# One copy of the scan carries per unit instead of four, idle matmuls moved, and all chains merged anew

## The edit

The copy of `carry1` stands behind the four scans of a unit and copies four columns in one instruction; its semaphore counts one per unit. A scan waits for the carry at j = 0 only. Whoever overwrites `drive` or the set's buffers waits for the one count of the whole unit. The matmuls of zeros are placed anew, from 66 to 72 in all, and the order strings and the bank plan are new.

```diff
-AWAKE = {('A', 0, 'T', 0): 1, ('A', 0, 'qkv', 0): 2, ('H', 0, 0, 0, 'g'): 30, ('B', 2, 'dt', 0, 1): 9,
-         ('B', 3, 'dtp', 0, 0): 1, ('B', 5, 'h112', 0, 0): 2, ('H', 1, 1, 3, 'cw'): 1}
+AWAKE = {('A', 0, 'T', 0): 1, ('A', 0, 'qkv', 0): 2, ('H', 0, 0, 0, 'g'): 30, ('B', 2, 'dt', 0, 0): 5,
+         ('B', 3, 'pj', 0, 0): 4, ('B', 3, 'dtp', 0, 0): 3, ('B', 3, 'dt', 0, 0): 7}
...
-        scan_ok, carry1_ok = both("scan_ok", CT), both("carry1_ok", CT)
+        scan_ok, carry1_ok = both("scan_ok", CT), both("carry1_ok", 1)
...
                 engine.wait_ge(mine_y_ok[s].sem, mine_y_ok[s].at(OWNED_BEFORE[u], n))
-            else:
-                engine.wait_ge(carry1_ok[s].sem, carry1_ok[s].at(unit(u)[0], n))
+            engine.wait_ge(carry1_ok[s].sem, carry1_ok[s].at(unit(u)[0], 1))
...
                         dve.wait_ge(drive_ok[s].sem, drive_ok[s].at(c, j + 1))
-                        if u:
-                            dve.wait_ge(carry1_ok[1 - s].sem, carry1_ok[1 - s].at((u - 1) // SETS, j + 1))
+                        if u and j == 0:
+                            dve.wait_ge(carry1_ok[1 - s].sem, carry1_ok[1 - s].at((u - 1) // SETS, 1))
                         dve.tensor_tensor_scan(f, pj[s][:, j, HIST:HIST + n], f, carry1[:, j:j + 1], ALU.mult,
                                                ALU.add).then_inc(scan_ok[s].sem, 1)
                         yield
-                        dve.wait_ge(scan_ok[s].sem, scan_ok[s].at(c, j + 1))
-                        dve.tensor_copy(carry1[:, j:j + 1], f[:, n - 1:n]).then_inc(carry1_ok[s].sem, 1)
                         if u in OWNED:
+                            dve.wait_ge(scan_ok[s].sem, scan_ok[s].at(c, j + 1))
...
                             ins.then_inc(mine_y_ok[s].sem, 1)
-                        yield
+                            yield
+                    dve.wait_ge(scan_ok[s].sem, scan_ok[s].at(c, CT))
+                    dve.tensor_copy(carry1[:], drive[:, :, n - 1]).then_inc(carry1_ok[s].sem, 1)
+                    yield
```

More of the change, by code:

```diff
@@ L141 @@
 ORDER = {
[L142 to L146, removed]
-           "HHHHHHHHHHHHHHHHHHHHHHHHHHHHHHH"),
@@ L148 @@
[L148 to L158, removed]
@@ L159 @@
-    "POOL": ("BAAABBAAAHAHABHBHHBHHHBALHHHBAAHHHHAAHBLBBRLHBBHHRHRHBHAHHBAHBHLAHHHHLHHLAARBBAAHRHHRHBHBHHHHLHHHHHH"
-           "HRTLTTTLTRRHHHHHHHHHHHTTHTTHTHTHHHHHHHHHHHHHHT"),
-    "SP": "BAWWWWWWWALWWBWWWABLLRWWWLLRRARRLBRLLLLRRRLRRLLRRLLRRTT",
-}
[L163 to L166, removed]
@@ L169 @@
-AWAKE = {('A', 0, 'T', 0): 1, ('A', 0, 'qkv', 0): 2, ('H', 0, 0, 0, 'g'): 30, ('B', 2, 'dt', 0, 1): 9,
-         ('B', 3, 'dtp', 0, 0): 1, ('B', 5, 'h112', 0, 0): 2, ('H', 1, 1, 3, 'cw'): 1}
+    "PE": ("BAAAAABAAAABBBBBBBHHHHHAHHAAAHHAHAAHAAHHHHHHHHHHHHHHHHHBHHBHHBHHHHBHHBHBHHHHHHHHLHLBLBBLHHAHHHHHHHHH"
+           "HAAAAAAHALHALHHHHLLHHHHBHHBBHBLBLHBLBBBLHHRRLRHHHHRHRHRLHHRRHHHHLHHHHHHRHRHRRRHHHHHHHHHHHHHHHHHHRHHH"
+           "HLLHLRHHLHLLHLHHHLLAHHHAHHHAAABAAAABBBBBLBLBBLRRRRLLHHHHHRRHRHHHRHRHHHLHHHHHHLHRHRRHHHHHRHHHRHHHHHHH"
+           "HHHHRHRHHHHLHLHLHHHHLHHHHHHHTHHHHTHHHHTLTTTLTLTLTTTTTRRRRLLTTLRLRLHRHRHTHHHHHHHHRRTRRHHHHLHHRHHHLHHH"
+           "HHHHHHHRHHHHHHHHHHHHHHRHHHHHHHHHTHHTHTTHTHTTTHHTTTTHHHHHTHTHHHHHHHHHHHHHHHHTHHHHHHTHHHHHHHHHHHHHHHHH"
+           "HHHHHHHHHHHHHHHHHHHHHHHHHHHHHHH"),
@@ new lines @@
+    "ACT": ("BAWBWAWAWAWWAABBAWAWWBAABWAABBHWHHAWWHAWHAHBBAAHBAHHBHHHHHHHBAWABAHHWHWLHHBAHHWAHLBLBWBHHHAWHHWHHBAA"
+           "BHBLWALBBAHWWHBHWLHWABLLBRLLBBHALRLBABALLRHLLHLLRHHRLLLHBHBRLHHHHARHLBLLRRRRRRHBHHRAHRHRHHRHRLRHRRHH"
+           "LRLRRHRLHLHHHALAABAABRBALABBLARABLARLLHLLLLHRHLRHLHLHHLHLLRBLHLLBBHHBRRHHRRHLRHRHRRRHHRRRHHRRRLHRRHH"
+           "LHRHLRHHHHHHHTTTTTLTTLRTTTLRRTLTRLRLLLHLLHHRTHLHTLLLHHLRRRHLLRLRHRRLHRHRRRHHRHLRHLRLRHHHHRRRHHRHHTTH"
+           "TTTHTTTTTHHHTTHHHHHHHTHHHHTHHHHHHHHHHHHHHHHH"),
@@ new lines @@
+    "DVE": ("BAWWBAWWWWWAAAAAAAAWBWBWBBAHWABBWHBHBWWAHWAAHAAHHBHAWBAAWLLLHLHWLHWHWHLLLLLLALBLBLLBLBBHWAHBBWBHLLLW"
+           "RRLRALLBHRLWABHLWWWAWLHARAALABBALRLRLRRLRLRLRLRLRRLRRLRLBHBRBBLBRHLRRLBHRLRLHHLLLRLRLLRRLRHLLHRRLRLL"
+           "RRHLHRRRLBLRRHRAHLLLLLLRLLRLLRRLLRRRLRRRHLRRRHLLLLLALLRRRRRLBRRAARAAAAAALBLRBRLRRBRLRRLRRRLRLRHRLBLR"
+           "LLHHLRRLRRRBLHHRRLBBRLBLLLLHLLRHRLRRLRHRLRRRRRHRLLRLLLLRLRHLHRRRRHLRLLRLRHRLRLLHLLRLLHRHRLRLTTRRRTTL"
+           "RTTLRLLTLTTTLRTRRRRTRTRRRRRRRTTRLLLLRRTRTTHLRTHTRLTTTTLTTTTLTTLHLLLLRHRLHHRHLRRLRRRHRHRRRHHHLLHRLLRL"
+           "HHLLHLHRRRRRRRHRHRRRRHTTHTTHHTTTTTHHTTTTTTTTHHRTTTHTHTTTHTTTTTTTTTTHHHHHHHHHHHHHHHHHHHHTTTT"),
@@ new lines @@
+    "POOL": ("BAAABBAAAHAHABHBHHBHHHBALHHHBAAHHHHAAHBLBBRLHBBHHRHRHAHBHAHBBHHLHHAHHLHHLAARBBAAHRHHRHBHBHHHHLHHHHHH"
+           "HRTLTTTLTRRHHHHHHHHHHHTHTTTHTHTHHHHHHHHHHHHHHT"),
+    "SP": "BAWWWWWWWBAWWLWRWAWLLWBWWLLLRRABRRLLRLLLRRRRLLRRRLLRRTT",
+}
+BANKS = ("2345672324574632574326535764325764325745374374374376257623576667426743276753753452437675267435276"
+         "2762437625437624537264537236465246573253467464265732567363726435627462365732657324675263473754732"
+         "5432653246523465723467263247543627543567462754632572572575472654732654763542765234627345267345274"
+         "62342425762734652734652734652734")
```

## The program it belongs to

```python
conv = silu(causal_conv(hidden @ in_proj_w.T, conv_w) + conv_b)
X = conv.reshape(B, L, NHEADS, HEADDIM)
dt = softplus(einsum('blhp,hp->blh', X, dt_w) + dt_b)
decay = exp(dt[..., None] * -exp(A_log))
drive = dt[..., None] * Bp * X
s = decay_t * s + drive_t          # over all 2048 tokens, s carried from token to token
y = Cp * s + Dp * X
...
out = (y * gate) @ out_proj_w.T
```

## Baseline

| what | before |
|---|---|
| time, median of 3 runs | 351.31 us (350.0 to 352.46) |
| the profiled execution's own time | 351.46 us |
| its span, slowest core (core 4) | 348.9 us |
| spans of the 8 cores | 345.3 to 348.9 us |
| TensorE busy | 322.6 us (92%) |
| VectorE busy | 299.7 us (86%) |
| ScalarE busy | 270.6 us (78%) |
| GpSimd busy | 136.8 us (39%) |
| chain that ended last | TensorE 46%, VectorE 18%, ScalarE 14%, DMA 8%, issue 8% |
| 200 to 210 us: TensorE and VectorE busy, granted clock | 7.59 and 9.55 us, 1.00 |
| 210 to 220 us: the same | 8.04 and 8.83 us, 0.66 |
| 230 to 240 us: the same | 6.67 and 8.83 us, 1.00 |
| matmuls of zeros | 66, of which 20 at the start |

### One profiled run, no edit

One profiled execution on the slowest core, in us unless ns is written; L12 is line 12 of the kernel. 1 busy time (PEld: TensorE's weight loads), 2 busy tenths in 40 slices (PEclk: granted clock), 3 DMA queues, 4 the chain that ended last, 5 costly groups with the idle time before them and its releaser, 6 DMA issues.

```text
span 348.9 us, 7059 instructions; the slowest of 8 cores (345.3 to 348.9 us)
## 1 busy us (share of the span) xinstructions
PE 322.6 (92%) x2480; PEld 225.4 (65%) x2482; DVE 299.7 (86%) x805; ACT 270.6 (78%) x521; POOL 136.8 (39%) x176
## 2 busy tenths in 40 slices
PE   8897999999999999999999886978988999999984
PEld 3655878885776575566866543555856766566971
DVE  5889988898999769889899998798988989697763
ACT  4889979999989987884489567888654999895462
POOL 2225574638223583523523424111372323225234
PEclk9999999999999999999999996999999999999999
DMA  7993076743120060200140014001011010000010
GB/s 160 295 325 101 3 187 186 147 128 105 30 62 0 17 165 3 51 12 0 33 90 2 0 34 89 1 0 32 2 25 36 6 28 0 3 0 2 4 45 17
DMA packets 24955, 21.17 MB, mean 61 GB/s; under 512 B 17832, under 2 KB 23464, under 8 KB 24408
## 3 DMA queue, kind: packets, MB, share of 16 engines
q1 hardware_dynamic: 24920, 20.72, 23.3%
HBM read 15.99 MB, written 0.52 MB: 47 GB/s over the span
## 4 chain that ended last, share of the span: by engine, by line
PE 46%; DVE 18%; ACT 14%; DMA 8%; issue 8%; POOL 4%; SPq 1%; POOLq 0%; ACTq 0%; DVEq 0%
PE bank L720 9%; PE bank L713 9%; PE bank L714 9%; PE bank L715 9%; PE bank L725 6%; DMA X<-in_wpack_dram 6%; DVE X L1548 4%; ACT L1053 3%; DMA xTl<-X 3%; DVE drive L1593 2%; ACT Wh L1061 2%; DVE sg L1501 1%; ACT hTh L1155 1%; DVE drive L1587 1%; DVE kqv L1462 1%
## 5 line engine op out<-in xcount | busy, mean ns | idle before, releaser
L1715 POOL TENSOR_TENSOR hTl<-sg,hTh 128x256 f16<-128x256 f32 (+5 forms) x76 | 63.1, 832 | 125.9 <-ACT hTh L1155 125.5
L1053 ACT ACT_TABLE_LOAD x46 | 59.0, 1283 | 0.8
L713 PE MATMUL bank<-yTh,Wh 128*128 128x256 f16 (+1 forms) x180 | 56.1, 312 | 0.4 <-ACT sg L1146 0.3
L715 PE MATMUL bank<-yTh,Wl 128*128 128x256 f16 (+1 forms) x180 | 56.0, 311 | 0.0
L714 PE MATMUL bank<-yTl,Wh 128*128 128x256 f16 (+1 forms) x180 | 56.0, 311 | 0.0
L720 PE MATMUL bank<-Wh,hTh 128*128 128x256 f16 (+1 forms) x184 | 44.4, 273 | 1.9 <-ACT hTh L1155 1.7
L1548 DVE SCALAR_TENSOR_TENSOR X<-pj,sm,X 128x256 f32<-128x256 f32 (+1 forms) x72 | 43.0, 603 | 2.4 <-ACT X L1216 1.8
L720 PE MATMUL bank<-Wl,hTh 128*128 128x256 f16 (+1 forms) x184 | 44.3, 272 | 0.0
L1146 ACT ACTIVATE sg<-bank 128x256 f32<-128x256 f32 (+5 forms) x76 | 32.3, 425 | 15.3 <-POOL hTl L1715 8.7
L1501 DVE SCALAR_TENSOR_TENSOR sg<-bank,sg 128x256 f32<-128x256 f32 (+5 forms) x76 | 35.4, 471 | 8.8 <-ACT sg L1146 3.9
L1155 ACT ACTIVATE hTh<-sg 128x256 f16<-128x256 f32 (+5 forms) x76 | 34.5, 455 | 8.2 <-DVE sg L1510 5.0
(11 more groups left out here) (207 smaller groups left out, 862.9 us busy)
## 6 DMA issues: line engine op xcount, KB each, us to landing
xa<-in_x_dram SPq DMA_DIRECT2D x8, 256.0 KB, 7.6
mine_y<-in_wpack_dram SPq DMA_DIRECT2D x2, 1024.0 KB, 10.7
pj<-in_wpack_dram SPq DMA_DIRECT2D x1, 1024.0 KB, 9.6
X<-in_wpack_dram SPq DMA_DIRECT2D x1, 1024.0 KB, 13.2
tok<-in_x_dram SPq DMA_DIRECT2D x4, 256.0 KB, 4.9
tok<-in_x_dram SPq DMA_DIRECT2D x2, 512.0 KB, 6.4
drive<-in_wpack_dram SPq DMA_DIRECT2D x1, 1014.0 KB, 15.9
pj<-in_wpack_dram SPq DMA_DIRECT2D x1, 896.0 KB, 10.0
```

The costliest lines, as they stand in the source:

```text
L713: pe.matmul(dst, lhs[0], rhs[0], start=first, stop=False, skip_group_check=True)
L715: return pe.matmul(dst, lhs[1], rhs[0], start=False, stop=last, skip_group_check=True)
L1053: act.preload_act_table_set(functions)
L1715: pool.tensor_tensor(hTl[0:m, n % HR, 0:cols], sg_of(which, u, i)[0][0:m], hTh[0:m, n % HR, 0:cols], ALU.subtract).then_inc(h_lo, 1)
```

## Forecast, written ahead of the run

Between 180 and 260 us a loop through VectorE, ScalarE and the token transfers bounds the kernel, TensorE waiting on it. Zeros -0.3, clock -2.0, copies -0.8 and merge 0 sum to -3.1 us: 348.2 us, between 344.8 and 352.2.

## Timing with the edit

The kernel now needs 1.4% more time.

The changed kernel took 355.29 us, the median of 4 executions (354.07 to 357.98). The kernel before took 350.65 us in the same comparison (349.71 to 352.46). The ratio is 1.014, with a 95% interval of 1.010 to 1.0179: the kernel became slower, by 1.4%. The forecast was 348.2 us in a range of 344.8 to 352.2.

What follows compares the result with a forecast made beforehand.

Steps and rivals of the forecast that it cites:

- Nine matmuls of zeros off the path: TensorE, core 4: nine zero matmuls (2.14 us) leave the path; a later transfer eats most, leaving 0.3 us won.
- The clock is probably kept on more cores: Core 4 from 213.20 to about 219.05 us runs at half clock; keeping full clock wins 2.0 of 2.9 us.
- Fewer carry copies: VectorE's carry copies: 3.5 us in 24 become 1.2 in six; not all on the path, 0.8 of 2.3 us won.
- The new merge: The change's new order of instructions: may cost or gain a little, counted as 0.
- The strongest way to the other side: A ScalarE or VectorE instruction behind a late wait idles TensorE, clock lost again: about 355 us; slower by over 1%: 0.14.

## Review

### Why the prediction was wrong

**The main cause is one that the forecast did not have: the fetches of the instruction streams fell onto the transposes of the tokens.** The single carry copy takes 18 copies and 11 waits out of VectorE's stream (953 entries instead of 982) and the new merge reorders TensorE's, so that blocks of instructions are fetched at other points of the work. In the changed kernel such blocks fell into transfers of `xTl` (the low half of the transposed tokens) near 100, 213 and 266 us. Near 100 us, on the three cores struck, the transfer landed after 4.4 to 5.5 us instead of 2.4 to 2.5, and on the slowest core the clock fell to 1.2 GHz for 3.4 us behind the wait. Near 266 us it landed after 3.3 to 4.3 us instead of 2.4 on all cores. Near 213 us it had been late before already, 3.7 to 5.1 us beside two loads of 256 KB; the new order of the loads took these away, which by itself gives 3.0 to 3.3 us, but with the fetches in their place it was 4.5 to 5.1 us. TensorE waited 3.2 to 6.2 us for `xTl` in all, instead of 1.3 to 2.9.

That the fetches do this was tested on a second chip. With 17 tiny instructions put into VectorE's stream at the start of the changed kernel, and nothing else, the wait near 266 us went from 1.6 back to 0.7 us and the mean span of cores 4 to 7 from 347.61 to 346.67 us (standard errors 0.28 and 0.23). With TensorE's fetches moved too, by cutting the opening zeros into narrower matmuls, the wait near 213 us went from 1.8 to 0.3 us and the mean to 346.05 us, against 346.02 us of the kernel before. Both steps together are well clear of noise; the second alone is not, and a wait near 213 us is not always worth its length: in the kernel before, the new order of the loads removed 0.4 to 1.9 us of it and cores 4 to 7 gained nothing (346.07 against 346.01 us). The time of the whole kernel was then 0.9935 (0.9908 to 0.9961) of before, where the changed kernel's had been 1.0006, but that is set by cores 2 and 3, whose own clock differed as well (0.983 against 0.977, and 0.971 before).

**Nine matmuls of zeros off the path, forecast as 0.3 us won because a later transfer would eat the rest of their 2.14 us.** Most of it was eaten, but not by the transfer. The new zeros alone, on top of the single copy, started the dt matmuls 1.6 us sooner, and the wait for VectorE's release of the next bank grew from 1.09 to 2.36 us. That combination was even slower than the single copy alone, by 2.3 us (358.04 against 355.71) and on cores 4 to 7 by 1.3 us. Its timeline shows zeros set ahead of a wait for data, but behind the release of their bank, running for 1.64 us at half clock with the data there; that they are the whole of the loss was not run.

**"The clock is probably kept on more cores", forecast as 2.0 us won.** This step failed. The change was to close the gap behind which the slowest core lost its clock. On that core it did (granted clock 0.995 instead of 0.990), but between 20 us and 340 us five of the eight cores lost the clock for 3.4 us or more before, and five after. In the profiled executions the mean of the eight granted clocks went from 0.993 to 0.991, and the new slowest core lost its clock at a new place, at 104 us, behind a wait of 2.77 us that had not been there.

**Fewer carry copies, forecast as 0.8 us won.** The sign was wrong. The copies' busy time did fall from 3.5 us, to 1.5 us in the changed kernel and to 2.5 us where only the copy was changed, since a copy of four columns can be held while GpSimd works (1.12 us and 0.70 us instead of 0.16; once, for 0.69 us, in the changed kernel). With the single copy alone the kernel took 355.71 us, 1.0063 (1.0027 to 1.0099) of before. Part of that is the fetch: with VectorE's fetches moved as well it was 1.0044 (1.0016 to 1.0071), and the mean of cores 4 to 7 fell from 347.88 to 347.12 us. The rest of about 1.1 us may go with the held copies, but that was read from the trace and not run by itself. The rival is that the next unit may write its drive only when the whole unit before is scanned and copied. The traces leave it little room: in the kernel before, VectorE's order already had the last copy of a unit ahead of the next unit's first drive at four of the five borders between units. It was not run either. The Trainium skill, page "VectorE: DVE Perf Modes", section "Mode 2×_2P", wants an outermost dimension longer than one, and even (or odd and equal in source and destination), for the mode in which a copy uses both ports. The rows agree: no copy of one column was held, six on core 4 having run inside a GpSimd operation, and both merged copies of four columns that began inside one were. The kernel before had such a copy already, in its first mixer: of eight of 128x4 one, at 37.74 us, took 0.46 us beside GpSimd instead of 0.16, though one that began inside a tiny GpSimd operation of 128x2 was not held.

**The new merge, counted as 0.** It was put at nothing without a reason, and this step failed too. As an order of work it is near nothing: with the fetches moved away, the whole change stands at 346.05 against 346.02 us on cores 4 to 7. As a placing of instructions in the streams it is where a good part of the loss comes from: the waits near 100 and 213 us lie at TensorE's blocks, and were not there, or shorter, with the single copy in the old order. The order of SyncE's loads, the part of it that looked guilty, is not: put back, the kernel stayed at 1.0137 of before (1.007 to 1.0204), above the 1.0006 of the changed kernel on that chip, and put into the kernel before it gave 0.9963 (0.9934 to 0.9992).

**The strongest way to the other side, about 355 us.** It named an instruction behind a late wait, TensorE idle for 2 us more, and the clock lost again. The time came out there (355.29 us) and the slowest core shows just such a wait and such a loss, but what came late was a transfer that a fetch had held up, and no instruction in the order. That the number fits is luck in part.

**Open.** The 1.4% were measured on one chip; on the chip of the experiments the slowest cores run at a lower clock in every kernel, and the changed kernel differed from before by 0.06% in time and by 1.6 us on cores 4 to 7. That moving the fetches would return the whole 1.4% on the first chip was not run. On its slowest core the waits for `xTl` grew by 3.7 us (2.5 to 6.2) and the half clock cost about 1.7, together at most 5.4 of the 7.0 us by which that core is longer than before (345.4 to 352.4); the other 1.6 us have no row that names them.

### What to carry to other kernels

Count the instructions that a change adds to or takes from each engine's stream, not only their durations: taking some away moves every later block fetch of that engine, and a fetch that falls into a transfer on which TensorE waits can cost more than the instructions did. When a wait for a DMA has grown and its issue has not moved, look in the DMA view of just that stretch for a row of kind "instruction", and compare with a core that did not wait; a few tiny instructions at the start, where nothing waits for them, tell whether the fetch is the cause and may be the cure. When a granted clock differs between the chips or cores that are compared, take the cores that are undisturbed. Merging small copies into a wider one on VectorE needs a look at what GpSimd does at that moment, since the wider one may be held.

### What the runs showed of the hardware that was not expected

- One fetch packet of 0.02 MB or even 0.01 MB delayed the landing of a DMA transpose by much more than its share of the bytes: 5.5 us instead of 2.4 with a q8 packet inside it, 3.4 us instead of 2.5 with a q14 packet, while the queues' shares in these stretches were 4.7% and 0.6%.
- Whether a fetch strikes differs from core to core within one execution of one program: three of eight were struck near 100 us, all eight near 266 us.
- A copy of 128x4 in float32 lasted 1.12 us beside a GpSimd operation and ended 0.03 us after it; 24 copies of 128x1 never took over 0.155 us, six of them inside a GpSimd operation.
- Two loads of 256 KB issued beside a DMA transpose made it land after 3.7 to 5.1 us; without them it took 3.0 to 3.3 us.
